# One unread identity product in each of three waits of TensorE, and values placed one step later

## The diff under test

A `keep_clock` of one product is put at three places of TensorE's program: in the third attention after the values of the first pair and ahead of the first scores, in every attention ahead of the last projection, and in `ffn1` between the first expert's down-projection and its sums of squares. In the third attention VectorE places the values of tiles 2 and 3 one step later, after the second shift, and the mix of tile 1 waits for all four tiles of values.

```diff
@@ mix(t)
                         if here:
-                            pe.wait_ge(kv.v_ready, due(kv.v_ready, t + 1))
+                            pe.wait_ge(kv.v_ready, due(kv.v_ready, TILES if t == 1 else t + 1))
@@ attention, TensorE
                         kv.values(pe, 0, banks[6])
+                        keep_clock(pe, banks[1], 1)
                     scores(0)
...
                             mix(step - 2)
+                        if step == TILES + 2:
+                            keep_clock(pe, banks[0], 1)
                         if 0 <= step - 3 < TILES:
                             project(step - 3)
@@ attention, VectorE
                             kv.key_blocks(dve, 2)
                             kv.key_blocks(dve, 3)
+                        if step == 1 and here:
                             for t in range(2, TILES):
                                 kv.place_values(dve, t, banks[7])
@@ ffn1, TensorE
                         down(e)
+                        if e == 0:
+                            keep_clock(pe, banks[6], 1)
                         sum_squares(e)
```

## The program it belongs to

```python
def _L1_ffn_ref(x, Wr, br, W1, b1, g1, be1, W2, b2, g2, be2):
    ...
    h = jnp.einsum('td,edf->etf', xt, W1) + b1[:, None, :]
    h = _layernorm(jax.nn.relu(h), g1, be1)
    y = jnp.einsum('etf,efd->etd', h, W2) + b2[:, None, :]
    y = _layernorm(jax.nn.relu(y), g2, be2)
    ...
    out = jnp.einsum('te,etd->td', gate, y)
...
x = x + jnp.tanh(g_xattn[0]) * _L0_xattn_ref(_layernorm(x, axis=-1), ctx_1024, ctx_1024)
x = x + jnp.tanh(g_ffn[0]) * _L0_ffn_ref(_layernorm(x, axis=-1), ...)
x = x + jnp.tanh(g_xattn[1]) * _L1_xattn_ref(_layernorm(x, axis=-1), ctx_1024, ...)
x = x + jnp.tanh(g_ffn[1]) * _L1_ffn_ref(_layernorm(x, axis=-1), ...)
x = x + jnp.tanh(g_xattn[2]) * _L2_xattn_ref(_layernorm(x, axis=-1), ctx_1024, ctx_1024, ...)
x = x + jnp.tanh(g_ffn[2]) * _L2_ffn_ref(_layernorm(x, axis=-1), ...)
x = x + jnp.tanh(g_xattn[3]) * _L3_xattn_ref(ctx_1024, _layernorm(x, axis=-1), ...)
x = x + jnp.tanh(g_ffn[3]) * _L3_ffn_ref(_layernorm(x, axis=-1), ...)   # attention and experts
```

## Where the time went without the edit

| quantity | value |
|---|---|
| median of 3 runs | 1520.6 us (1518.99 to 1520.8) |
| profiled execution | 1517.68 us, of which its span 1515.9 us |
| mean granted clock of TensorE in the span | 0.965 |
| busy: TensorE / VectorE / ScalarE / GpSimd | 1330.4 / 1097.0 / 750.3 / 340.1 us |
| chain that ended last: TensorE / VectorE / ScalarE | 57% / 24% / 6% |

### Its profile

One profiled execution on the slowest core, in us unless ns is written; L12 is line 12 of the kernel. 1 busy time (PEld: TensorE's weight loads), 2 busy tenths in 40 slices (PEclk: granted clock), 3 DMA queues, 4 the chain that ended last, 5 costly groups with the idle time before them and its releaser, 6 DMA issues.

```text
span 1515.9 us, 28384 instructions
## 1 busy us (share of the span) xinstructions
PE 1330.4 (88%) x10852; PEld 884.6 (58%) x10852; DVE 1097.0 (72%) x3289; ACT 750.3 (49%) x1422; POOL 340.1 (22%) x282
## 2 busy tenths in 40 slices
PE   4788988898998998898898898889799899888987
PEld 3456745565665664466575575546566567445655
DVE  3566977877667697686875787777777769768774
ACT  0155635664344653576434553467443465367632
POOL 1021210540121220261013031053012113116200
PEclk8899999999999999999999999999999999999988
DMA  9000000000000000000000000000000000000000
GB/s 353 23 1 1 1 1 1 2 2 18 1 8 2 1 1 1 1 1 2 18 1 8 2 1 1 1 1 2 18 1 8 2 1 1 2 1 2 2 1 8
DMA packets 15094, 18.94 MB, mean 12 GB/s; under 512 B 2776, under 2 KB 13672, under 8 KB 14444
## 3 DMA queue, kind: packets, MB, share of 16 engines
q1 hardware_dynamic: 14960, 17.13, 3.3%
HBM read 16.08 MB, written 1.05 MB: 11 GB/s over the span
## 4 chain that ended last, share of the span: by engine, by line
PE 57%; DVE 24%; ACT 6%; issue 6%; POOL 2%; DVEq 0%; POOLq 0%; ACTq 0%
PE bank L1050 8%; PE bank L1061 6%; PE bank L1281 4%; PE bank L1487 4%; PE bank L1492 4%; PE bank L858 2%; DVE work L648 2%; PE bank L510 2%; DVE small L647 2%; PE bank L1480 2%; PE bank L1523 2%; DVE small L654 2%; PE bank L502 2%; PE bank L1910 2%; PE bank L1895 2%
## 5 line engine op out<-in xcount | busy, mean ns | idle before, releaser
L267 POOL TENSOR_TENSOR root<-variance,minus_half 128x2 f32<-128x2 f32 (+1 forms) x72 | 55.2, 767 | 627.9 <-DVE variance L284 387.0
L1103 ACT ACTIVATE work<-bank,w_f 128x512 f32<-128x512 f32 x128 | 87.9, 687 | 95.6 <-PE bank L1050 95.3
L1061 PEld LDWEIGHTS bank<-w_f1d,work 128*128 128x128 f32 x1024 | 119.1, 192 | 13.4 <-issue 13.4
L1050 PE MATMUL bank<-xnT,w_f 128*128 128x512 f32 x256 | 123.5, 630 | 0.0
L1661 ACT ACTIVATE work<-work,small 128x128 f32<-128x128 f32 x256 | 78.3, 388 | 84.8 <-DVE small L1788 84.8
L1061 PE MATMUL bank<-w_f1d,work 128*128 128x129 f32 x1024 | 119.9, 275 | 0.0
L1719 POOL TENSOR_TENSOR small<-small 128x16 f32<-128x16 f32 x32 | 92.9, 2902 | 106.2 <-DVE small L1747 104.6
L1746 DVE TENSOR_REDUCE small<-work 128x16 f32<-128x1024 f32 x48 | 58.4, 1217 | 40.9 <-ACT work L1625 39.2
L647 DVE TENSOR_REDUCE small<-bank 128x8 f32<-128x512 f32 x96 | 65.7, 684 | 29.3 <-PE bank L510 29.1
L1487 PE MATMUL bank<-w_x,cxT 128*128 128x512 f32 x128 | 62.3, 608 | 21.9 <-DVE work L1760 17.1
L1492 PEld LDWEIGHTS bank<-consts,work 128*128 128x128 f32 x576 | 64.2, 140 | 29.1 <-issue 16.8
(11 more groups left out here) (290 smaller groups left out, 3096.3 us busy)
## 6 DMA issues: line engine op xcount, KB each, us to landing
w_f<-in_f_dram SPq DMA_DIRECT2D x1, 2616.0 KB
w_f<-in_f_dram SPq DMA_DIRECT2D x1, 2180.0 KB, 26.0
w_x<-in_x_dram SPq DMA_DIRECT2D x1, 2115.0 KB
w_l<-in_l_dram SPq DMA_DIRECT2D x1, 2088.5 KB, 21.1
w_f1d<-in_f1d_dram SPq DMA_DIRECT2D x4, 512.0 KB
work<-in_x_dram SPq DMA_DIRECT2D x4, 256.0 KB, 3.5
work<-in_ctx_dram SPq DMA_DIRECT2D x4, 256.0 KB, 3.8
out_dram<-x SPq DMA_DIRECT2D x4, 256.0 KB, 2.3
```

What stands on the lines that cost most here:

```text
L1050: pe.matmul(banks[n % 3][:, :], k_f1["w1"][:, e * 512 + c * P:e * 512 + (c + 1) * P], xnT[:, :], start=True, stop=True).then_inc(up_done, 1)
L1061: pe.matmul(z_of(e, t)[:, 0:129], hT[e % 2][:, c, t * P:(t + 1) * P], w_f1d[:, c, e, :], start=(c == 0), stop=(c == 3))
L1103: act.activation(hT[e % 2][:, c, :], banks[n % 3][:, :], ACT.Relu, bias=k_f1["b1"][:, n:n + 1]).then_inc(hT_ready, 1)
```

## Expected

TensorE was taken to bound the stages behind the filled waits, VectorE the attention. Terms of 7.3, 5.2 and 1.2 us made 13.7, of which 12 to 13 were taken off: 1508 us predicted, between 1502 and 1517.

## Measured

New time over old: 0.9893, so faster.

| quantity | before | after |
|---|---|---|
| median of 4 runs each | 1520.7 us (1518.99 to 1524.8) | 1504.92 us (1504.45 to 1507.92) |
| ratio after to before | | 0.9893, 95% interval 0.987 to 0.9915 |
| profiled execution, and its span | 1517.68, 1515.9 us | 1507.92, 1506.1 us |
| mean granted clock in that span | 0.965 | 0.974 |

The kernel is 1.07% faster, 15.8 us by the medians. The profiled execution of after is the slowest of its four, and that of before lies under the median of before, so the two traces differ by 9.8 us only; what follows from them is about where time went, and the sizes are taken from the medians.

What follows compares the result with a forecast made beforehand.

Steps and rivals of the forecast that it cites:

- The mechanism: Where TensorE idles for VectorE, a product in the wait keeps the granted clock up in the TensorE-paced work behind it.
- The feed-forward part behind the second attention: Behind the last projection, four matmuls took 3.08 us where 1.78 was due: 1.3 us a block, 5.2 in four.
- no price behind the third attention: Stage after the third attention: the prediction's sum held no term for a saving there.
- The first sums of squares: Behind them eight matmuls took 5.38 us where 3.55 was due: 1.8 us a block, 7.3 in four.
- the clock would hold: At most of the filled waits the clock was expected to hold, and where it holds the whole excess comes back.
- One identity product costs 0.44 us: In each of the three waits, one product of 512 columns costs 0.44 us, fits and should delay no follower.
- 0.6 to 1.1 us: In the filled waits, the bare gap that the forecast expected to remain on TensorE.
- The forecast's doubt: One product may be too little in some blocks, so 12 to 13 us was taken off, not 13.7.
- The later placing: In the third attention, two tiles of values placed later let the second shift begin earlier: 0.3 us a block, 1.2 in all.
- VectorE's sum: In the attention, where VectorE sets the pace, the later placing takes nothing from its total work.
- The product ahead of the third attention's first scores: Before those scores TensorE waits 1.5 us; a product fits there, but the sum gave it no separate saving.

## Looking back

### Why the prediction was right, and where it was not

The main cause of the 15.8 us is the identity product in the wait ahead of each attention's last projection. Alone it took 11.7 us off (ratio 0.9923, 0.9892 to 0.9954); with everything else of the change and without it, the kernel took 1526.61 us against 1521.68, no gain at all; and with one column in place of 512 at the same place it took 1519.6 us against 1521.68, most of the gain gone. It works through TensorE's granted clock: in two traces with the 512-column product, none of the 16 starts of the third and fourth layers' feed-forward parts (from 4 us ahead to 6 us behind) has a fall of the clock, that is a stretch at 0.50 of full speed; in six traces without it, 30 of 48 have one. Behind the second attention four matmuls of 512 columns take 1.96 us with the 512-column product and 3.10 with the one column. The same product stands ahead of the second layer's part, the experts' stage, and there it shows no such effect: a fall begins in that window in 3 of 8 stages with it and in 9 of 24 without it; some work of TensorE lies between that product and the stage.

The forecast was 1508 us, between 1502 and 1517, and the kernel took 1504.92. The mechanism was forecast rightly: a product in the wait keeps TensorE's clock up in the matmuls behind it, where TensorE sets the pace. Several of the terms were not.

- *The feed-forward part behind the second attention gives back 1.3 us a block, 5.2 us.* This held: with the product ahead of the last projections alone that stage took 26.4 us in all four blocks, against 27.9, 6.2 us in all. In the trace of the whole change it is 4.6 us, as one block still lost 1.6 us to a fall near the stage's end. But the wait is not the only thing that decides: with VectorE's later placing alone, and the waits as long as before, the stage took 26.4 us in all four blocks too, and the last stage lost 5.3 us to falls in its place.
- *The same product was given no price behind the third attention.* This is the term that was missed. In the last block of the kernel before, the clock was low through 10 us of the last stage, and that stage took 35.4 us; with the product it took 30.9. These 4.5 us stand in the trace of before and were left out of the sum; how often such a fall comes in other executions is not known.
- *The first sums of squares give back 1.8 us a block, 7.3 us.* This step failed. The product between the first expert's down-projection and its sums of squares did what was asked: behind it, eight matmuls of 512 columns take 3.68 us and not 5.38 (3.55 was reckoned with), and in none of 12 stages with it does the clock fall there, against 18 of 20 without it. But alone it moved the time by nothing (1523.35 us against 1522.16, ratio 0.9984 to 1.0035): in its trace a fall came at the start of the same stage in three of four blocks instead. In the other block, without any fall, the stage took 80.6 us against 82.4, so the price of 1.8 us was right and what failed is that the clock would hold. By the traces the stage gained 1.6 us over four blocks in the whole change. The sum took each fall for independent of the others. Why the fall moves to the stage's start was not tested and stays open.
- *One identity product costs 0.44 us.* Wrong by a factor of two: 0.44 us is one instruction, and a product of that width is two, 1.02 us in the trace. It still fits in the waits of 0.99 to 1.6 us (the first attention takes 24.9 us with and without it), and leaves at most 0.7 us of them bare, where the forecast had 0.6 to 1.1 us. The forecast's doubt, that one product may be too little, rested on this error; whether a product of 0.44 us would have done was not tested.
- *The later placing is worth 0.3 us a block.* It was mis-sized, and for another reason than was given: in the traces the third attention takes 27.2 us with the placing alone and 28.0 to 28.2 before, about 0.9 us a block. In time it can't be told from zero alone (3.7 us by the medians, ratio 0.9964 to 1.0015). VectorE's sum is as it was, as forecast (1095.8 us busy against 1097.0); what vanished is its waits for TensorE's fourth scores (0.38 us) and last mix (0.23 us), and these come from the clock. With the product ahead of the first scores alone and without the placing, in the block in which the clock did not fall there, the attention took 27.2 us as well, with TensorE's wait ahead of the second transpose at 2.39 us as before. So the placing is worth nothing where the clock holds and some 0.6 us where it falls (27.2 against 27.8 us with a fall at the same place).
- *The product ahead of the third attention's first scores* was given no term of its own, and alone it brought none (1523.07 us against 1522.16).

So 13.7 us were summed from 7.3, 5.2 and 1.2, of which the first hardly came; a price that was not in the sum (behind the third attention) and a larger saving inside the third attention, where falls vanished or lost their price, filled its place. That the total came out near is partly luck.

The Trainium skill, on the page "TensorE: Matmul & The Clock Gate" (Part 1, on the HAM clock gate), says that the number of slow matmuls at a kernel's start differs between runs of one kernel. The runs here show the like over the whole span: in 29 runs of the kernel before, one with a mean granted clock of 0.973 spanned 1512.1 us and one with 0.953 spanned 1531.0. The same section puts the penalty of the ramp under 1% of a typical kernel's span. Falls within the span have a price beside it here: the change, which adds work and mostly takes such falls away, is worth 1.07% (interval 0.85 to 1.3).

### What to carry to other kernels

Where TensorE waits about a microsecond at a stage's end and then leads the next stage, read the granted clock of the stretch behind the wait and compare same-shaped matmuls there and elsewhere: the wait may be the smaller price. Here filling it with an unread product paid only where the product occupied most of the wait (1.02 us, not 0.28), and a fall that a product took away came back some 13 us earlier in the same stage, so each fill has to be timed by itself. Do not add up falls of the clock as if each were bought off alone, and read all four blocks, not one. Before a shorter wait is named as the cause of a gain, look for a block in which the clock did not fall and compare the stage's time there.

### What the runs showed of the hardware that was not expected

- A run of the same kernel on one core varies by more than most of the parts of this change: 1513.85 to 1532.84 us over 29 runs of before. The granted clock goes with it, from 0.973 down to 0.953 in the runs named above.
- The falls are tied to more than the wait just ahead of them. With the same instructions right ahead of it, the start of the expert stage `ffn1` has no fall in any of four blocks of before, one in three of four with a product some 13 us later in the same stage, and none with the later placing alone. With the later placing alone the waits ahead of the last projections are as long as before (14.9 us over 12), yet a fall begins at such a wait in the first attention in three of four blocks, where before had none, and none behind the second attention, where before had four.
- Parts do not add up: the three other parts without the product ahead of the last projections gave 1526.61 us against 1521.68 (ratio 0.9998 to 1.0042), though the traces show the third attention 1.1 us a block shorter with them.
